# Recurrence: the transpose of the normalised tile moved behind the first masks, chunk 0 spread in one go, the condition's columns two slots later

### What is the reference?

```python
def step(S, inputs):                       # per head, 64 x 64 state
    rt, kt, vt, wt = inputs
    kv = kt[..., :, None] * vt[..., None, :]
    y = jnp.einsum('bhi,bhij->bhj', rt, S + u[None, :, :, None] * kv)
    S = wt[..., :, None] * S + kv
    return (S, y)
...
yn = ((y - mean) * jax.lax.rsqrt(var + LN_EPS)).reshape(b, t, c)
yn = yn * ln_w + ln_b
x = x + yn @ W_o
...
u = gelu(cond @ W_proj + b_proj)           # the condition, 2 rows
logits = (u @ W_u)[:, None, :] + einsum('bnd,dc->bnc', x, W_e)
```

### What does the change do?

Three moves of instructions; nothing is added or left out. TensorE: `turn_yn` comes after the first two masks of the slot. ScalarE: both parts of chunk 0 are spread in slot -3, and the condition's columns (Gelu, hence two table loads) move from slot -3 to slot -1. VectorE: the clears of A and state move from the head of the program to slot -2, and `set_up` is counted in two steps.

```diff
             if n == -1:
                 pe.wait_ge(wo_in, 16)
                 pe.wait_ge(consts, 1)
-                pe.wait_ge(set_up, 1)
+                pe.wait_ge(set_up, 2)
...
             weigh(n + 1, 0)
             weigh(n + 1, 1)
+            masks(n, 0)
             if n >= 2:
                 turn_yn(n - 2)
-            masks(n, 0)
             weigh(n + 1, 2)
             weigh(n + 1, 3)
...
             if n == -3:
-                condition_columns()
-            if n == -2:
                 act.wait_ge(set_up, 1)
                 put_apart(0, 0)
-            if n % 2:
+                put_apart(0, 1)
+            if n == -1:
+                condition_columns()
+            if n > 0 and n % 2:
                 put_apart((n + 1) // 2, 1)
...
         for l in range(1, LEVELS):
-            nc.vector.memset(half(kq[l][0][:], 1 << l, 1), 0.0)
-        for b in range(B):
-            nc.vector.memset(A[b][:], 0.0)
-        nc.vector.memset(state[:], 0.0).then_inc(set_up, 1)
+            last = nc.vector.memset(half(kq[l][0][:], 1 << l, 1), 0.0)
+            if l + 1 == LEVELS:
+                last.then_inc(set_up, 1)
         dve.wait_ge(set_up, 1)
         for n in range(FIRST, NT):
+            if n == -2:
+                for b in range(B):
+                    nc.vector.memset(A[b][:], 0.0)
+                nc.vector.memset(state[:], 0.0).then_inc(set_up, 1)
+                dve.wait_ge(set_up, 2)
```

### What does the profiler show before the change?

How to read it: one execution, slowest core, us unless ns; L and a number is a source line. 1 busy time by engine, 2 the same in 40 slices (tenths; PEclk the granted TensorE clock), 3 DMA queues, 4 the chain that set the end, 5 groups by cost and what they waited for, 6 DMA issues and landing times.

```text
span 990.0 us, 15059 instructions
## 1 busy us (share of the span) xinstructions
PE 852.8 (86%) x4805; PEld 686.6 (69%) x4805; DVE 398.2 (40%) x1174; ACT 313.4 (32%) x839; POOL 255.9 (26%) x487
## 2 busy tenths in 40 slices
PE   4999799946699988899998871999999999999990
PEld 4466499732244546677777761999999899999990
DVE  0642334335675467777777664111111111111115
ACT  1110022211121275665565354232322322323320
POOL 1078112247300110322223211122222223223210
PEclk9999989985798999999999775999999999999995
DMA  7571079962100020000000005899999989999947
GB/s 249 198 254 60 23 247 351 353 204 85 49 1 0 1 65 1 1 12 12 12 11 13 17 16 199 306 355 337 343 344 324 344 334 332 348 342 334 351 144 260
DMA packets 75230, 178.94 MB, mean 181 GB/s; under 512 B 17983, under 2 KB 44946, under 8 KB 63026
## 3 DMA queue, kind: packets, MB, share of 16 engines
q1 hardware_dynamic: 56882, 142.21, 40.3%
q0 software_dynamic: 9744, 25.84, 7.4%
q10 hardware_dynamic: 8560, 10.36, 2.9%
HBM read 153.61 MB, written 24.77 MB: 180 GB/s over the span
## 4 chain that ended last, share of the span: by engine, by line
PE 40%; DMA 7%; ACT 6%; DVE 6%; issue 3%; POOL 2%; SPq 0%; ACTq 0%; DVEq 0%; POOLq 0%
PE b_yp L483 14%; PE b_hp L474 13%; DMA b_xr<-tokens,b_token 6%; PE wkv_pm L1115 3%; PE wkv_pa L1137 2%; DVE wkv_A L1526 2%; ACT wkv_rp L1334 1%; PE wkv_pz L1152 1%; ACT wkv_left L1386 1%; PE b_tp L463 1%; ACT wkv_yn L1372 1%; PE wkv_pf L1174 1%; PE wkv_py L1197 1%; DMA both<-picked 1%; ACT wkv_rfull L1381 1%
## 5 line engine op out<-in xcount | busy, mean ns | idle before, releaser
L513 ACT ACTIVATE b_hT<-b_hp,b_ba 128x128 f32<-128x128 f32 x376 | 102.1, 382 | 249.7 <-PE b_hp L474 249.7
L474 PEld LDWEIGHTS b_hp<-b_xT,b_wa 128*128 128x128 f32 x1504 | 178.1, 195 | 4.1 <-issue 1.8
L474 PE MATMUL b_hp<-b_xT,b_wa 128*128 128x128 f32 x1504 | 178.6, 278 | 1.2 <-DVE b_xT L524 1.2
L483 PE MATMUL b_yp<-b_wb,b_hT 128*128 128x256 f32 x752 | 169.9, 379 | 0.0
L483 PEld LDWEIGHTS b_yp<-b_wb,b_hT 128*128 128x128 f32 x752 | 139.3, 190 | 17.0
L574 POOL DMA_INDIRECT picked<-b_yo,b_dest x47 | 46.7, 994 | 253.6 <-DVE b_token L543 228.0
L524 DVE COPY b_xT<-b_tp 128x256 f32<-128x256 f32 x47 | 20.0, 425 | 165.2 <-PE b_tp L463 165.2
L533 DVE TENSOR_TENSOR b_yo<-b_yp,b_bb 128x256 f32<-128x256 f32 x47 | 20.0, 425 | 146.7 <-PE b_yp L483 146.7
L1115 PE MATMUL wkv_pm<-span,rate 128*128 128x512 f32 x128 | 61.6, 610 | 3.8 <-ACT wkv_right L1316 2.0
L1526 DVE COPY_PREDICATED wkv_A<-pick,wkv_pa 128x256 f32<-128x256 int32 x80 | 44.1, 552 | 43.9 <-PE wkv_pa L1137 41.8
L580 POOL DMA_INDIRECT b_xr<-tokens,b_token x47 | 45.6, 969 | 44.6 <-DVE b_token L543 30.5
(11 more groups left out here) (298 smaller groups left out, 1269.3 us busy)
## 6 DMA issues: line engine op xcount, KB each, us to landing
b_wa<-in_W SPq DMA_DIRECT2D x47, 1024.0 KB
b_wb<-in_W SPq DMA_DIRECT2D x47, 1024.0 KB
a_wa<-in_W1e SPq DMA_DIRECT2D x39, 256.0 KB, 3.6
a_wb<-in_W2e SPq DMA_DIRECT2D x39, 256.0 KB, 4.5
b_bb<-in_b SPq DMA_DIRECT2D x47, 128.0 KB
rows<-zero ACTq DMA_DIRECT2D x1, 4992.0 KB, 28.9
a_xr<-rows SPq DMA_DIRECT2D x39, 128.0 KB, 4.1
outs<-a_yo POOLq DMA_DIRECT2D x39, 128.0 KB, 3.9
```

What stands on the lines that cost most here:

```text
L474: last = nc.tensor.matmul(hp[b % 2][:, c // 4, c % 4, :], wa[b][:, k, c * P:(c + 1) * P], xT[b][:, k, :], start=(k == 0), stop=(k == KC - 1))
L483: last = nc.tensor.matmul(yp[b % 2][:, 0:D], hT[b][:, c, :], wb[b][:, c, :], start=(c == 0), stop=(c == C - 1))
L513: last = nc.scalar.activation(hT[b][:, c, :], hp[b % 2][:, c // 4, c % 4, :], ACT.Relu, bias=ba[b][:, c:c + 1])
```

### What were the times without the change?

| | before |
|---|---|
| median of 3 runs | 987.44 us |
| profiled execution, its own time | 991.61 us |
| its span | 990.0 us |
| TensorE matmul busy | 852.8 us (86%) |
| VectorE busy | 398.2 us (40%) |
| ScalarE busy | 313.4 us (32%) |
| GpSimd busy | 255.9 us (26%) |
| recurrence, first mask to first weights of tile 1 | 344.49 to 375.64 us |
| normalised tiles (first to last ScalarE instruction) | 398.1 to 577.9 us |

### What did the forecast say?

It took the recurrence to be bound by the order on each engine, with no engine full. From 987.4 us, less 4.8 for the slots, plus 0.4 for the start, it forecast 983.0 us, range 979.8 to 986.6.

### Faster or slower?

Change in run time: -0.35%.

The changed kernel takes 984.11 us (median of 19 runs, 981.66 to 986.73) against 987.44 us (median of 19 runs, 983.63 to 990.93): a ratio of 0.9965, 95% interval [0.9951, 0.9979], so 3.3 us less.

The account below looks back on a forecast made before the run.

Parts of the forecast that it names:

- Four slots of 1.2 us, 4.8 us: Recurrence slots 3, 5, 7, 9: TensorE's wait for the normalised tile falls under the masks, about 1.2 us each, 4.8 us.
- They carry on: Slots following 3, 5, 7, 9: the gains persist, since VectorE waits 2.70 us for the next weights and can begin earlier.
- Even slots unchanged, slot 2 slack: Even recurrence slots: nothing changes; slot 2's 1 us wait is slack, since VectorE's chain ends last there.
- The start, +0.4 us, at most 1.4: Start: clears leave the path, spreads precede chunk 1's exponentials; next steps 0.6 us earlier to 1.4 later, put at +0.4.
- The way to the other side, 990.4 us: Rival: VectorE and ScalarE tie the slots, masks' gain is slack, start's half clock adds 3 us; no separate chance given.

Follow-up runs that it names:

- first pair of traces: Kernel before and whole change, each profiled once; recurrence 255.78 us before and 252.15 us after.
- Second pair: Unchanged copies of the kernel before and of the whole change, traced again, one run each: 989.34 us and 983.89 us.

### Why was the prediction right, and which terms were off?

The program runs in slots, one for each tile of 128 tokens; the "start" is what runs from ScalarE's fourth exponential to the weights of the second tile (tile 1), the "tail" what runs from the weights of the last tile to the routing table.

**The size.** The forecast was 983.0 us, 4.4 less than before; measured were 984.11 us, 3.3 less. The main cause of the gain: in slots 5, 7 and 9 TensorE no longer waits for the normalised tile, and each takes 11.80 us instead of 13.34. With the transpose order undone and the rest kept, these slots were at 13.34 us and the kernel at 989.33 us; with the order alone they were at 11.80 and the kernel at 981.81 us. So the order is worth 5.2 to 5.5 us by the medians, of which the three slots are 4.6 and the rest is not located, and the new start costs 2.1 to 2.3; the steps measured against the kernel before have intervals of about 2 us to both sides. I had put 4.8 and 0.4. Both were too small, and that the two errors cancel in part in the sum is luck.

**Four slots of 1.2 us, 4.8 us.** The mechanism held, but the total was near by two errors that cancel: three slots gave 1.54 us each, 4.6 us, and the fourth none. The 1.54 us are the idle time of 1.11 us in front of the transpose, 0.2 us as the matmuls around it follow each other without a break, and 0.2 us at a second wait, for the scaled copy of the transposed tile, which now is ready before TensorE has formed its weights. The fourth, slot 3, took 13.42 us instead of 13.34. Its weights ran at half clock (granted 0.54 from 412.3 to 416.0 us; 1.00 in the same place before), twelve matmuls in 2.67 us instead of 1.50. I had counted a slot's wait as gained without asking whether TensorE would keep its clock; in front of these weights it waited 1.43 us for the spread rows, against 1.02 before. The new order is not needed for it: slot 3 was at half clock in all six traces of changed kernels, also with the order undone, behind 1.22 us of idle time. The Trainium skill, "TensorE: Matmul & The Clock Gate", section "What's actually happening", says that the throttled state is the default and that activity lifts it; the traces agree, with 0.50 to 0.54 behind such idle stretches and 1.00 in slot 5, where TensorE is busy 11.79 of 11.80 us. The length of the idle time just before does not decide it alone: in front of slot 2 it was 1.20 us with full clock behind it before, and 1.21 us with half clock after.

**"They carry on", as VectorE waits 2.70 us for the next weights.** Right: the first weights of tile 5 came 3.00 us later than before (425.77 against 422.77 us, with the first mask 1.15 us later), those of tile 11 1.62 us earlier (498.51 against 500.13): 4.62 us in three steps, with nothing given back in the even slots between (12.4 to 12.5 us each in both).

**Even slots unchanged, slot 2 slack.** Right for slots 4 to 10, wrong for slot 2. With the late transpose in even slots alone the kernel took 987.43 us, as before, but slot 2 took 12.35 us instead of 12.90 at full clock, so it was not all slack; slot 3, at half clock, took 0.30 of it back. In the whole change slot 2 lost 0.3 us to half clock.

**The start, +0.4 us, at most 1.4.** The start itself took 29.23 us, 1.38 more than in the first trace of the kernel before and 0.71 more than in the second. How much of this is the change is not settled, nor where the rest of the 2.1 to 2.3 us lies: the old start took 30.72 us in the kernel with the late transpose in even slots alone, where nothing of it was changed. The steps came as named: the clears left the path of VectorE's first rows, chunk 1's exponentials began 1.8 to 2.8 us later, TensorE idled 3.48 us, and six masks took 7.26 us, 2.1 more than at full clock. The condition's columns cost 0.79 us where they are now, two slots later, as TensorE's masks wait for exponentials that lie behind the table loads. Put back ahead of the spread they made the start 1.67 us longer still, since one table load of 1.28 us then stands between the spread and the exponentials and more masks run at half clock, and the kernel took 989.14 us; 3.28 us of this lie in the tail, at half clock there. The Trainium skill, "ScalarE: Activation LUTs", section "What ACT_TABLE_LOAD costs", has about 1.28 us for the load and, with a drain of 1.38 us, 2.66 us for a switch. The load took 1.28 us here, but the drain is not seen: the load began 0.02 us behind ScalarE's last exponential, and the next instruction 0.01 us behind the load.

**The way to the other side, 990.4 us.** It did not come: the slots' gain was no slack, as 1.54 us in each of three slots arrived in full. Its other half did, more half clock in the start, but at 0.7 to 1.4 us and not at 3.

**The balance.** Over the recurrence, in us, first pair of traces: start +1.38, tile 1 to tile 13 -4.14 (147.04 to 142.90), slots 12 and 13 -0.90 (half clock in one trace of before), tail +0.03; together -3.63. Second pair: +0.71, -4.21, 0.00, -0.17; together -3.67. The medians differ by 3.3, so what lies behind the recurrence came earlier by about the same amount, as forecast.

### What carries over to other kernels?

Where an in-order engine waits for a result that its next independent work does not need, put that work first; look for a second wait further down that the same move removes, and expect some more than the idle time itself (here 1.54 us a slot for 1.11 us of idle). Count such a gain slot by slot, and leave out the slots that have another wait ahead of them, where the engine may come out at half clock. What two table loads on a side engine cost depends on their place and not on their length: 0.79 us in one slot, and more where they stood between the rows and the exponentials that TensorE waits for. Look at what the engine's idle time is before moving them. And test each part of a change alone: here one part gained over 5 us and the other lost about 2.

### What did the runs show of the hardware?

The half-clock stretches of the slots repeat, those of the old start do not. Two traces of one kernel had them in the same slots, but for slot 13 (10.99 and 10.11 us), and the recurrence the same to 0.04 us (255.78 and 255.78; 252.15 and 252.11), though the old start, the same instructions in three kernels, took from 27.64 to 30.72 us over four traces. Small changes of order far ahead went with a tail (from the weights of the last tile to the routing table), whose instructions were never touched, of 53.84 to 61.51 us, at granted clocks of 1.00 and 0.50 in the same 10 us of it. That is twice what the change itself gained.

The length of one idle stretch does not tell the clock behind it. About 1.2 us in front of slot 2 were followed by half clock in the three traces that have the condition's columns two slots later, and by full clock in the five others; 1.34 and 1.35 us in front of slot 13 by full clock in one trace of the kernel before and by half clock in the other. What sets where the tail's clock falls was not settled: it would need kernels that shift the tail in small steps and change nothing else.
